# A vision block on one core: feed-forward scales with fewer operations, down product and residual in one pass, output weights split on other engines, exponential table loaded ahead

### What is the reference?

```python
def act_quant(x):
    scale = 127.0 / clip(max(abs(x), axis=-1), 1e-5, None)
    return clip(round(x * scale), -128, 127) / scale
def weight_quant(w):
    scale = 1.0 / clip(mean(abs(w)), 1e-5, None)
    return clip(round(w * scale), -1, 1) / scale
def bitlinear(x, w): return act_quant(x) @ weight_quant(w).T

# x (64, 96, 96, 3): 16x16 patches -> 64 images x 36 tokens x 768
h = patches(x) @ W                                   # 256 channels
n = layernorm(h)
kv = n @ latent_w + latent_b                         # 72 latents, keys and values
q = einsum('btc,hcl->bhtl', n, Wd_w) + Wd_b          # 16 heads
a = softmax(causal(q @ kv.T / 4))
h = h + reshape(a @ kv) @ out_w + out_b              # out_w (1152, 256)
n = layernorm(h)
g, u = bitlinear(n, w_gate), bitlinear(n, w_up)      # 1024 wide
h = h + bitlinear(square(relu(g)) * u, w_down)
```

### What was edited?

The factor 127 is folded into the maxima, so that the scale of the hidden layer is a maximum, one operation and a reciprocal; the clamp becomes a per-row bound `least`, made by GpSimd and one reciprocal of VectorE for each pair. VectorE scales the down product from PSUM and adds it to `h` in one pass, with two PSUM banks in turn. GpSimd scales the output weights in place and makes their low part, ScalarE makes the high part before the first step. A one-column exponential stands at the end of ScalarE's `first()`. In the first step the exponential stands behind chunk 3 and the totals behind chunk 5 (4 and 6 before).

```diff
# PE slot
-                        if s >= 2:
-                            pe.wait_ge(down_kept, s - 1)
+                        if s >= 3:
+                            pe.wait_ge(final, s - 2)
...
-                            pe.matmul(ps[:, DOWN_BANK, 0:C], ...
+                            pe.matmul(ps[:, DOWN_BANKS[(s - 1) % 2], 0:C], ...
# ACT slot
-                    if tile_in(s - 1):
-                        act.wait_ge(down_psum, s)
-                        act.wait_ge(deq_done, s)
-                        if s >= 3:
-                            act.wait_ge(final, s - 2)
-                        nc.scalar.activation(down[:, (s - 1) % 2, :], ps[:, DOWN_BANK, 0:C], ACT.Identity, scale=deq[:, (s - 1) % 2:(s - 1) % 2 + 1]).then_inc(down_kept, 1)
# ACT step: ow_hi leaves the loop over i; ACT first, at its end:
+                    for third in range(3):
+                        act.wait_ge(ow_scaled, third + 1)
+                        nc.scalar.copy(ow_hi[:, ow_third(third), :], ow[:, ow_third(third), :]).then_inc(ow_hi_done, 1)
+                    nc.scalar.activation(table_scratch[:, :], eps[:, 0:1], ACT.Exp).then_inc(table_loaded, 1)
# DVE slot
-                        dve.wait_ge(unit_steps, US * (s // 2 + 1))
+                        dve.wait_ge(least_done, s // 2 + 1)
...
-                        dve.tensor_scalar(habs[:, s % 2:s % 2 + 1], hmax[:, :], unit[:, s:s + 1], EPS, ALU.mult, ALU.max).then_inc(scale_steps, 1)
+                        dve.tensor_scalar(habs[:, s % 2:s % 2 + 1], hmax[:, :], 1.0 / 127, least[:, s:s + 1], ALU.mult, ALU.max).then_inc(scale_steps, 1)
                         dve.wait_ge(scale_steps, n + 2)
-                        dve.reciprocal(hinv[:, :], habs[:, s % 2:s % 2 + 1]).then_inc(scale_steps, 1)
-                        dve.wait_ge(scale_steps, n + 3)
-                        dve.tensor_scalar(hscale[:, s % 2:s % 2 + 1], hinv[:, :], unit[:, s:s + 1], 127.0, ALU.mult, ALU.mult).then_inc(scale_steps, 1)
+                        if s >= 2:
+                            dve.wait_ge(hq_done, s - 1)
+                        dve.reciprocal(hscale[:, s % 2:s % 2 + 1], habs[:, s % 2:s % 2 + 1]).then_inc(scale_steps, 1)
+                    if tile_in(s - 2):
+                        dve.wait_ge(down_psum, s - 1)
+                        dve.wait_ge(deq_done, s - 1)
+                        dve.scalar_tensor_tensor(out=tile_of(s - 2), in0=ps[:, DOWN_BANKS[s % 2], 0:C], scalar=deq[:, s % 2:s % 2 + 1],
+                                                 in1=tile_of(s - 2), op0=ALU.mult, op1=ALU.add).then_inc(final, 1)
...
-                        dve.tensor_tensor(xabs[:, p % 2, :], xmax[:, :], eps[:, 0:1].to_broadcast([P, 2]), ALU.max).then_inc(in_steps, 1)
+                        for i in range(2):
+                            ins = dve.tensor_scalar(xabs[:, p % 2, i:i + 1], xmax[:, i:i + 1], EPS, 1.0 / 127, ALU.max, ALU.mult)
+                        ins.then_inc(in_steps, 1)
                         dve.wait_ge(in_steps, n + 2)
-                        dve.reciprocal(xinv[:, :], xabs[:, p % 2, :]).then_inc(in_steps, 1)
-                        dve.wait_ge(in_steps, n + 3)
                         if p >= 2:
                             dve.wait_ge(xq_done, 2 * (p - 1))
-                        dve.tensor_tensor(xscale[:, p % 2, :], xinv[:, :], most_whole[:, 0:1].to_broadcast([P, 2]), ALU.mult).then_inc(in_steps, 1)
+                        dve.reciprocal(xscale[:, p % 2, :], xabs[:, p % 2, :]).then_inc(in_steps, 1)
+                    p = pair_at(s, 4)
+                    if p is not None:
+                        dve.wait_ge(unit_steps, US * p + 4)
+                        dve.reciprocal(least[:, 2 * p:2 * p + 2], least_inv[:, p % 2, :]).then_inc(least_done, 1)
# DVE step: ow_lo leaves the loop over i; wd_sum is copied ahead of that loop
# POOL slot: one more operation for each pair, the sum with h goes
+                        pool.tensor_scalar(least_inv[:, p % 2, :], xcube[:, :], gu_scale[:, 1:2], 1.0, ALU.mult, ALU.mult).then_inc(unit_steps, 1)
...
-                    if tile_in(s - 2):
-                        pool.wait_ge(down_kept, s - 1)
-                        pool.tensor_tensor(tile_of(s - 2), tile_of(s - 2), down[:, s % 2, :], ALU.add).then_inc(final, 1)
# POOL step, between the difference to the maximum and the shares
+                    if early(g, 1):
+                        for third in range(3):
+                            pool.wait_ge(ow_hi_done, third + 1)
+                            pool.tensor_tensor(ow_lo[:, ow_third(third), :], ow[:, ow_third(third), :], ow_hi[:, ow_third(third), :],
+                                               ALU.subtract).then_inc(ow_split, 1)
# POOL, ahead of the pipeline
+                for third in range(3):
+                    pool.tensor_scalar(ow[:, ow_third(third), :], ow[:, ow_third(third), :], shrink[:, 2:3], 1.0, ALU.mult, ALU.mult).then_inc(ow_scaled, 1)
```

More of the change, by code:

```diff
@@ L102, in vit_tower @@
         magic = sb("magic", [P, 1], F32)
-        most_whole = sb("most_whole", [P, 1], F32)
         magic16 = sb("magic16", [P, 1], F32)
@@ L120, in vit_tower @@
         wmean = sb("wmean", [P, 3], F32)
-        gu_scale = sb("gu_scale", [P, 1], F32)
+        gu_scale = sb("gu_scale", [P, 2], F32)
         with ExitStack() as one:
@@ L316, in _ @@
                 dve.memset(unmagic16[:, :], -MAGIC16).then_inc(memsets, 1)
-                dve.memset(most_whole[:, :], 127.0).then_inc(memsets, 1)
                 dve.memset(ones16[:, :], 1.0).then_inc(memsets, 1)
@@ L514, in vit_tower @@
             xqT = after_moves[:, I:I + 4 * C].bitcast(BF16).rearrange("p (b i k t) -> p b i k t", b=2, i=2, k=KC)
-            down = after_moves[:, I + 4 * C:I + 8 * C].bitcast(F32).rearrange("p (b c) -> p b c", b=2)
             stats = sb("stats3", [P, 2, 6], F32, two)
@@ L520, in vit_tower @@
             less_mean = sb("less_mean3", [P, 2, 2], F32, two)
+            table_scratch = sb("table_scratch", [P, 1], F32, two)
             xmax = sb("xmax", [P, 2], F32, two)
@@ L524, in vit_tower @@
             xcube = sb("xcube", [P, 2], F32, two)
-            xinv = sb("xinv", [P, 2], F32, two)
             xscale = sb("xscale", [P, 2, 2], F32, two)
             unit = sb("unit", [P, TILES], F32, two)
+            least_inv = sb("least_inv", [P, 2, 2], F32, two)
+            least = sb("least", [P, TILES], F32, two)
             hmax = sb("hmax", [P, 1], F32, two)
             habs = sb("habs", [P, 2], F32, two)
-            hinv = sb("hinv", [P, 1], F32, two)
             hscale = sb("hscale", [P, 2], F32, two)
@@ L543, in vit_tower @@
             ffn_kept = sem("ffn_kept")
+            ow_scaled = sem("ow_scaled")
             ow_hi_done = sem("ow_hi_done")
             ow_split = sem("ow_split")
+            table_loaded = sem("table_loaded")
             ap_zero = sem("ap_zero")
@@ L587, in vit_tower @@
             unit_steps = sem("unit_steps")
+            least_done = sem("least_done")
             xq_done = sem("xq_done")
@@ L602, in vit_tower @@
             down_psum = sem("down_psum")
-            down_kept = sem("down_kept")
             final = sem("final")
@@ L626, in vit_tower @@
             EXP_BEHIND, TOTALS_BEHIND = 4, 6
+            FIRST_EXP_BEHIND, FIRST_TOTALS_BEHIND = 3, 5
             SEG_ORDER = (2, 3, 0, 1, NJ)
@@ L641, in vit_tower @@
             PAIRS3 = TILES // 2
-            IS, US, SS = 4, 3, 4
-            IN_BANK, GATE_BANK, UP_BANK, DOWN_BANK = 3, 4, 6, 0
+            IS, US, SS = 3, 4, 3
+            IN_BANK, GATE_BANK, UP_BANK, DOWN_BANKS = 3, 4, 6, (0, 1)
             LATE_OUT = GROUPS - 2
@@ L666, in y_of, with ow_third @@
                 return y_last if g == GROUPS - 2 else y
+            def ow_third(n):
+                return slice(n * LC // 3, (n + 1) * LC // 3)
             def early(g, n):
@@ L987, in slot @@
                         pe.wait_ge(hq_turned[(s - 1) % 2], 16 * ((s + 1) // 2))
-                        if s >= 2:
-                            pe.wait_ge(down_kept, s - 1)
+                        if s >= 3:
+                            pe.wait_ge(final, s - 2)
                         else:
-                            pe.wait_ge(out_kept, 2 * LATE_OUT)
+                            pe.wait_ge(out_kept, 2 * LATE_OUT if s == 1 else 2 * GROUPS - 1)
                         for n in range(NI):
-                            pe.matmul(ps[:, DOWN_BANK, 0:C], hqT[(s - 1) % 2][:, n, :], wdT[:, n, :], start=(n == 0), stop=False)
-                        pe.matmul(ps[:, DOWN_BANK, 0:C], offset16[:, :], wd_sum[:, :], start=False, stop=True).then_inc(down_psum, 1)
+                            pe.matmul(ps[:, DOWN_BANKS[(s - 1) % 2], 0:C], hqT[(s - 1) % 2][:, n, :], wdT[:, n, :], start=(n == 0), stop=False)
+                        pe.matmul(ps[:, DOWN_BANKS[(s - 1) % 2], 0:C], offset16[:, :], wd_sum[:, :], start=False, stop=True).then_inc(down_psum, 1)
                 def step(g, has_values, has_out):
@@ L1110, in slot @@
```

(39 more changed lines are left out.)

### Where does the old version spend its time?

The page is one execution under the profiler, slowest core; times in us unless marked ns, Lnnn a source line. Parts: engine busy times, 40 slices in busy tenths (PEclk is TensorE's granted clock), DMA queues, the critical chain, the costliest instruction groups (busy, mean ns, idle before and its releaser), DMA issues.

```text
span 386.1 us, 8351 instructions
## 1 busy us (share of the span) xinstructions
PE 311.9 (81%) x3026; PEld 243.0 (63%) x3035; DVE 306.9 (79%) x760; ACT 243.0 (63%) x430; POOL 129.5 (34%) x223
## 2 busy tenths in 40 slices
PE   0799979846883949999999999996978996667764
PEld 0699979724673728687876878783745663444432
DVE  2177996775989697898988789897686889999980
ACT  2165556737564683767778376775766658777752
POOL 0323332130123222204021220403225748888762
PEclk9999998959696885999999699995789999999995
DMA  7966900004031528437374742735332233333443
GB/s 293 374 168 231 340 3 2 0 3 135 6 103 36 117 79 180 151 103 184 110 164 135 181 125 91 183 116 137 88 106 99 69 57 79 73 92 84 111 114 105
DMA packets 69321, 46.60 MB, mean 121 GB/s; under 512 B 43680, under 2 KB 68512, under 8 KB 68768
## 3 DMA queue, kind: packets, MB, share of 16 engines
q1 hardware_dynamic: 68992, 45.97, 42.4%
q10 hardware_dynamic: 288, 0.10, 0.2%
HBM read 13.55 MB, written 2.36 MB: 41 GB/s over the span
## 4 chain that ended last, share of the span: by engine, by line
PE 36%; DVE 22%; issue 7%; ACT 6%; DMA 5%; POOL 1%; SPq 0%; ACTq 0%; POOLq 0%
PE ps L790 11%; PE ps L874 9%; PE ps L816 5%; PE ps L838 3%; DVE hmax L1337 3%; DVE qt_memory L1334 3%; DMA qT_memory<-qp 3%; PE ps L928 2%; DVE qp L1234 2%; DMA qp<-qp 2%; DVE y L1318 2%; PE ps L858 2%; PE ps L993 2%; ACT qp L1066 2%; ACT e L1144 2%
## 5 line engine op out<-in xcount | busy, mean ns | idle before, releaser
L874 PE MATMUL ps<-z_memory,ow_hi 128*128 128x288 f16 x288 | 60.2, 293 | 2.3 <-issue 2.2
L1066 ACT ACTIVATE qp<-ps,qbias 128x288 f16<-128x288 f32 x72 | 35.3, 500 | 32.0 <-PE ps L790 31.2
L1507 POOL TENSOR_TENSOR e<-s,top 128x64 f32<-128x64 f32 (+4 forms) x40 | 18.6, 497 | 99.4 <-DVE top L1278 99.4
L1234 DVE SCALAR_TENSOR_TENSOR qp<-ps,qbias,qp 128x288 f16<-128x288 f32 x72 | 34.9, 505 | 19.3 <-ACT qp L1066 19.2
L790 PE MATMUL ps<-xnT_hi,wq_hi 128*128 128x288 f16 x144 | 44.7, 311 | 3.6 <-PEq L124 2.6
L790 PE MATMUL ps<-xnT_lo,wq_hi 128*128 128x288 f16 x144 | 44.6, 309 | 0.0
L790 PE MATMUL ps<-xnT_hi,wq_lo 128*128 128x288 f16 x144 | 44.2, 307 | 0.0
L874 PE MATMUL ps<-z_memory,ow_lo 128*128 128x288 f16 x144 | 42.0, 292 | 0.0
L1480 POOL TENSOR_TENSOR xnT_lo<-xnT_hi 128x1024 f32<-128x1024 f32 x18 | 34.1, 1892 | 20.8 <-ACT xnT_hi L1102 20.3
L1318 DVE TENSOR_TENSOR y<-ps,y 72x512 f16<-72x512 f32 x56 | 36.6, 684 | 3.4 <-ACT y L1085 2.8
L874 PEld LDWEIGHTS ps<-z_memory,ow_hi 128*128 128x128 f16 x288 | 27.2, 100 | 15.5 <-issue 4.5
(11 more groups left out here) (175 smaller groups left out, 841.1 us busy)
## 6 DMA issues: line engine op xcount, KB each, us to landing
qT_memory<-qp SPq DMA_DIRECT2D x72, 144.0 KB
z_memory<-y SPq DMA_DIRECT2D x63, 144.0 KB
xr<-in_x_dram SPq DMA_DIRECT2D x2, 2304.0 KB, 11.6
xr<-in_x_dram SPq DMA_DIRECT2D x2, 1152.0 KB, 8.6
out_dram<-h SPq DMA_DIRECT2D x18, 128.0 KB, 2.0
z_memory<-qT_memory SPq DMA_DIRECT2D x9, 144.0 KB
wd<-in_L_attn_Wd_w_dram SPq DMA_DIRECT2D x2, 576.0 KB
z_memory<-in_L_attn_out_w_dram SPq DMA_DIRECT2D x9, 128.0 KB
```

Source lines behind the costliest of these rows:

```text
L874: mm = pe.matmul(ps[:, out_bank(g, m), 0:GT], w[:, c, m * P:(m + 1) * P], z[:, g % 2, c, part, :], start=(n == 0), stop=(n == 3 * LC - 1))
L1066: nc.scalar.activation(qp[:, c, 0, :].rearrange("p (r w) -> p r w", w=GRID), by_row(ps[:, Q_BANKS[c % 3], 0:GT]), ACT.Identity, bias=qbias ...
L1234: dve.scalar_tensor_tensor(out=qp[:, c, 1, :].rearrange("p (r w) -> p r w", w=GRID), in0=by_row(ps[:, Q_BANKS[c % 3], 0:GT]), scalar=qbias ...
L1507: ins = pool.tensor_tensor(seg(e, n), seg(s, n), per_tile(top, n), ALU.subtract)
```

### What were the times without the change?

| what | value |
|---|---|
| time, median of 3 runs | 384.94 us (383.96 to 385.63) |
| profiled execution | 387.9 us, span 386.1 us |
| busy over the span | PE 311.9, DVE 306.9, ACT 243.0, POOL 129.5 us |
| DVE, POOL busy, 330 to 350 us | 19.11, 16.33 of 20 us |
| PE granted clock, 310 to 370 us | 1.00 of full speed |
| ACT L1140, scaled copy of the down product | 0.47 us each |
| first step: ACT idle before its first projection copy (103.11 us) | 2.88 us, for PE |
| first step: ACT L1186, high part of the output weights, 115.51 us | 2.58 us for 3 |
| first step: DVE idle before the q copy at 112.32 us | 0.89 us, for ACT |
| DVE L1337, row maximum, 316 to 354 us | 1.22 us each |

### Did it help?

The kernel now needs 1.1% less time.

The changed kernel took 382.32 us (median of 20 runs, 378.33 to 384.45) against 385.5 us for the kernel before (20 runs, 383.52 to 388.02). The ratio of the fast runs alone is 0.9892, 95% interval 0.9869 to 0.9915. That is 1.1% or, of 385.5 us, 4.2 us less (3.3 to 5.0 by the interval); the two medians as they stand are only 3.2 us apart.

The account below looks back on a forecast made before the run. VectorE was taken to be near the end of the chain in all three touched parts. First step 2, middle 1, last slots 1 and end 0.9 us sum to 4.9 us less: 380.6 us, range 377.5 to 384.2.

Parts of the forecast that it names:

- First attention step: VectorE, almost without a gap from 97 to 124 us, loses three low parts and a 0.9 us wait: 2 us less.
- 2 us of some 4 should stay: First attention step: of some 4 us taken off, the next queries' transfer bounds what follows, leaving about 2 us.
- 1 us of delay: Ahead of the first step: high-part copies and table load take about 3.9 us where ScalarE idled 2.9 us.
- First slots: Start of the feed-forward: no term of its own; steps between the counted parts were taken as bounded by TensorE.
- Middle: Feed-forward, 330 to 350 us, VectorE bound: a pair of tiles loses 1.5 us, gains 1.3; five pairs give 1 us.
- 0.55 and 0.49 us: Middle of the feed-forward: VectorE time each pair of tiles loses with the old input maximum (0.55) and input scale (0.49).
- put at 0.42 us: Middle of the feed-forward: each of two fused passes per pair of tiles costs VectorE about 0.42 us.
- Last slots: End of the feed-forward: period 3.57 us falls to VectorE's own 3.4 us, 1 us over five slots.
- The mechanism named: Last slots: relu stands behind ScalarE's copy of the down product, so VectorE waits 0.41 us for a projection.
- End: Very end: 0.47 us on ScalarE, 0.72 on GpSimd and a hand-over become one 0.42 us pass, 0.9 us less.
- The way to the other side: VectorE waiting for down product, GpSimd's weight split: 1 us in step 0, 0.2 in 18 slots; 389.5 us; slower 0.06.

### Why was the prediction right, and where it was wrong?

Each of the 18 tiles of the feed-forward takes one round of the engines' lists, called a slot, and VectorE's row maximum in it serves as a milestone; "maximum 6" is that of the sixth tile. "Late tile" is one whose transposing DMA landed over a microsecond later than the same one elsewhere.

**The main cause.** The change took 1.1% (4.2 us) off, and most of it is the feed-forward, where VectorE is the bound and one of its scale operations was dropped for each tile. With the feed-forward part alone changed the kernel took 3.3 us less than before (ratio 0.9915), and the feed-forward shrank from 84.9 to 81.0 us. With everything changed but the hidden layer's scale in its old form, only 0.3% was left (0.9965, interval 0.9925 to 1.0004) and the feed-forward lasted 84.6 us. So one operation of 0.21 us and its hand-over, 0.24 us for each tile, decide some 3 us (2.6 us against the changed kernel's 82.0, 3.6 against 81.0 of kernels without a late tile). The fused pass is not where they come from: with the shorter scales but the down product copied and added as before, the feed-forward already lasted 81.8 us. VectorE's slot without a wait is 2.86 us there and 3.23 with the fused pass.

Each part was priced by putting it back into the changed kernel: 3.6 us for the hidden layer's scale, 1.0 for the input scale, 0.8 for the fused pass. Together that is more than the 3.9 us that the feed-forward gave with that part alone changed, so the parts are not independent.

Total and direction were forecast rightly (380.6 us, with 384.2 as the upper end; 4.9 us less against 4.2), but the parts were not. That the total came so near is partly luck: the first step gave 1.2 us less than said, and the first slots, put at nothing, gave 1.7 us.

**First attention step: 2 us forecast, about 0.8 found.** The step that failed is "2 us of some 4 should stay". From VectorE's first large sum of a feed-forward weight to its copy of the next queries into tiles the two kernels with the old step took 37.1 and 37.3 us, the six with the new one 36.1 to 36.8. VectorE's 3.1 us of low parts became 2.67 us of waiting for the queries' transfer. The last piece of that transfer waits for the last chunk's low part, and the low parts of the output weights had stood behind that chunk, not ahead of it. So the chunk's low part was done only 0.3 us sooner, 33.2 us behind the first large sum (116.30 - 83.14) against 33.5 (117.05 - 83.58). When the third ternary weight was moved behind that chunk as well, the tiles started no sooner (36.5 us), because TensorE's sum of the down weights (1.89 us) then came last.

Taking the table load out of the projection copies freed almost nothing either. VectorE's wait for ScalarE at that place was 0.73 us, against 0.89 before, as ScalarE now waited for TensorE's product. Timeline of the kernel after:

```profile
111.35 0.50 ACT L1070 ACTIVATE qp<-ps,qbias 128x288 f16<-128x288 f32 x1 [1.94 <-PE ps L794]
```

In the kernel before the same copy started at 111.79 us without a wait, and both are 28.21 us behind the first large sum. The first step alone gave 1.3 us on the whole time, with an interval from 2.9 us faster to 0.2 slower. The weights' high parts and the table load ahead of the step, for which 1 us of delay had been counted, cost less: counted from the first large sum, ScalarE's first copy there started 0.4 us later than before (103.06 - 83.14 against 103.11 - 83.58) and its second 0.1 us sooner. The load took 1.28 us in both traces; the Trainium skill, "ScalarE: Activation LUTs", section "What ACT_TABLE_LOAD costs", gives about 1283 ns for the load, and these traces agree; the drain of about 1380 ns that it adds does not show in them, as the exponential started at 110.92 us behind a load from 109.63 us.

**First slots: nothing forecast, 1.7 us found.** The prediction's sum had no term for them; it took what lies between its parts as bounded by TensorE. Between maxima 1 and 6 the time fell from 26.23 to 24.57 us. Between the third and the fourth maximum of the kernel before, 6.62 us, two tiny VectorE operations stood still until GpSimd was done. Timeline of the kernel before, GpSimd and VectorE:

```profile
313.50 1.89 POOL L1480 TENSOR_TENSOR xnT_lo<-xnT_hi 128x1024 f32<-128x1024 f32 x1 [3.61 <-ACT xnT_hi L1102]
...
314.42 0.99 DVE L1375 TENSOR_TENSOR xabs<-xmax,eps 128x2 f32<-128x2 f32 x1
...
315.59 0.73 POOL L1496 TENSOR_TENSOR h<-h,qp 128x256 f32<-128x256 f32 x1
315.64 0.69 DVE L1381 TENSOR_TENSOR xscale<-xinv,most_whole 128x2 f32<-128x2 f32 x1
```

314.42 + 0.99 and 313.50 + 1.89 are both about 315.4, and 315.64 + 0.69 and 315.59 + 0.73 both about 316.3. The two waits cost VectorE 1.4 us by the 0.16 us that such an operation takes alone. Either half of the change is enough against this, though no run puts back both and nothing else: with the input scale in its old form but no sum on GpSimd the stretch took 24.81 us, and with the sum on GpSimd but the new one-operand form 24.94 us.

**Middle: 1 us forecast, 1.06 found (maxima 6 to 13), out of larger parts than said.** The 1 us was meant for five pairs of tiles, and this stretch holds three and a half. Its prices were off in both directions. The input scale was credited with 0.55 and 0.49 us for its two old operations, but with them put back and no sum on GpSimd they took 0.16 and 0.23 us: most of the credit was waiting for GpSimd. The fused pass, put at 0.42 us, was busy for 0.48 us and made VectorE's slot 0.37 us longer (2.86 to 3.23), as it overlaps its neighbours. Taking it off VectorE again shortened this stretch from 29.29 to 27.42 us; putting the hidden scale's old form back lengthened it to 31.25 us, longer than before (30.35).

**Last slots: 1 us forecast; 0.5 us found in two traces without a late tile (16.7 to 16.2 us from maximum 13 to 18), and 0.56 us lost in the changed kernel's own.** The failed step is the count: 3.57 us was taken as the period of five slots, where it held for two and the mean of the five was 3.34. The new period is 3.23 us, below the 3.4 that was said (3.57 - 3.4 over five slots would have been 0.85 us). The mechanism named, the relu standing behind the copy of the down product on ScalarE, is real: with that copy put back the five slots took 17.5 us against 16.2. Timeline of that kernel, where the copy waits for TensorE, the relu follows it, and VectorE waits for the projection:

```profile
359.58 0.47 ACT L1146 ACTIVATE qp<-ps,deq 128x256 f32<-128x256 f32 x1 [1.20 <-PE ps L1000]
359.95 1.02 ACT L1108 ACTIVATE xnT_hi<-ps 128x1024 f32<-128x1024 f32 x1
360.50 1.22 DVE L1340 TENSOR_TENSOR qt_memory<-xnT_lo,ps 128x1024 f32<-128x1024 f32 x1 [0.80 <-PE ps L934]
```

In the changed kernel's profiled execution one transposed tile landed 1.3 us late:

```profile
353.45 1.24 SPq L765 DMA_TRANSPOSE qp<-qp  x1
...
357.90 1.05 PE L997 MATMUL ps<-wdT,qp 128*128 128x256 f16 x8 [1.97 <-DMA qp<-qp]
...
359.09 0.48 DVE L1348 SCALAR_TENSOR_TENSOR h<-ps,deq,h 128x256 f32<-128x256 f32 x1 [0.43 <-PE ps L998]
```

From issue to product that is 4.45 us; the same tile took 3.14 us (351.80 to 354.94) with the feed-forward alone changed. VectorE, which now takes the down product in its own order, waited for it, and the slot lasted 4.27 us. With the input scale in its old form the same tile took 4.69 us (353.13 to 357.82), so this is not a single accident; why the tile was late is open.

**End: 0.9 us forecast, 0.8 found** (11.65 to 10.85 us from the last maximum to the end of the span). With ScalarE's scaled copy and GpSimd's sum put back it was 11.87 us.

**The way to the other side** was VectorE held up by the down product in every slot, for 389.5 us in all. It happened in one slot of the profiled execution, not in eighteen.

### What carries over to other kernels?

Where one engine's list fills a loop's period without a gap, count its small operations: one of 0.2 us in every round was worth more than any other part of the change here. Moving a pass onto that engine to shorten a chain elsewhere (here off ScalarE and GpSimd) can cost in the steady part what it gains at the end, so price both stretches. Work taken off an engine just ahead of a wait is worth only the distance to the next chain, so look for the transfer and the other engine's product that end next.

### What did the runs show of the hardware that was not expected?

A VectorE operation on 128x2 values with two inputs in SBUF took 0.16 us when GpSimd was free and up to 0.99 us when a GpSimd operation with two SBUF inputs was under way, ending with it. VectorE operations with one SBUF tensor as input did not wait. Timeline of the kernel with the sum back on GpSimd, where three of them run inside a GpSimd product of two SBUF inputs (the square of the relu):

```profile
329.38 1.89 POOL L1484 TENSOR_TENSOR xnT_lo<-xnT_hi 128x1024 f32<-128x1024 f32 x1
330.56 0.21 DVE L1383 TENSOR_SCALAR xabs<-xmax 128x1 f32<-128x1 f32 x2
330.81 0.17 DVE L1388 RECIPROCAL xscale<-xabs 128x2 f32<-128x2 f32 x1
```

The Trainium skill, "SBUF — State Buffer", section "SBUF: two separate sides", says that the port pair which VectorE and GpSimd share is an exclusive lock: of a VectorE operation with two SBUF inputs and a GpSimd operation that reads SBUF, the one that starts first has it for the whole instruction, and the other waits. The rows of 314.42 and 315.64 us above agree.

The attention steps between the first step and the feed-forward run nearly the same instructions in all eight kernels and took 176.9 to 180.7 us, with other granted clocks of TensorE. Windows of the kernel before, and then of the one with the feed-forward alone changed (PE, PEld, DVE, ACT, POOL busy, then PEclk):

```profile
250.00:275.00 25.00, 21.23 (x232) 15.33 (x231) 22.46 (x61) 17.50 (x36) 5.51 (x14) 0.74 0.37 105
275.00:300.00 25.00, 21.01 (x155) 14.19 (x155) 17.83 (x49) 16.78 (x30) 9.54 (x19) 0.92 0.40 119
```

```profile
250.00:275.00 25.00, 20.91 (x240) 16.03 (x239) 21.39 (x59) 17.47 (x35) 4.92 (x12) 0.80 0.40 103
275.00:300.00 25.00, 20.17 (x154) 13.50 (x152) 18.80 (x53) 15.88 (x30) 12.31 (x26) 1.00 0.35 115
```

The granted clock is 0.74 and 0.92 of full speed against 0.80 and 1.00, in windows that do not hold exactly the same work. Over the whole stretch it was 0.88 in the kernel before (180.5 us) and 0.91 in the two shortest (176.9 and 177.3 us), but 0.90 in the longest (180.7 us), so the clock does not account for all of it. This spread of 3.8 us is as large as the whole effect of the change; parts of the change could be told apart only by the stretches between milestones, not by a kernel's total.
